# Causal masking in an attention kernel: token-ordered keys, and clearing by GpSimd in place of mask matmuls

## The edit

Keys now lie in token order, the same on all cores, without padding, so the padding masks go away. In the diagonal tile of entry e a row is later than a query if its place, less 16 times the core's number, is above the query's place in its unit. For entries 0 to 11 the diagonal mask matmul stays. From entry 12 on the diagonal tile is exponentiated unmasked, and GpSimd multiplies its 128x512 exponentials by a table of ones and zeros; the weighted matmul of that tile and the VectorE instruction that first reads it wait for this. GpSimd's loads for the late groups and the first two weight slices are issued between the clears, batch by batch; the 16 pieces of those weight slices come one every four batches, from batch 940 on, in place of all at once.

```diff
+FIRST_ONE = 12
+def ones_upto(e):
+    return e - FIRST_ONE + 1
+LATE_END = WINDOW_0 + (NGROUP - NEARLY - 1) * WINDOW + VALUES_AT + 1
...
-        diagneg, padneg = masks[:, 0:512], masks[:, 512:1024]
+        diagneg, diagone = masks[:, 0:512], masks[:, 512:1024]
...
                     for i, j in enumerate(tiles):
                         to = big[BUF["scores", b]][:, i * 512:(i + 1) * 512]
-                        masks = [m for m, on in ((padneg, j == 0), (diagneg, j == e)) if on]
                         ins = t.matmul(to, key_tile(j), qr[:, 4096 + e * 512:4096 + (e + 1) * 512],
-                                       start=True, stop=not masks)
-                        for m in masks:
-                            ins = t.matmul(to, ident[:], m[:], start=False, stop=m is masks[-1])
+                                       start=True, stop=j < e or e >= FIRST_ONE)
+                        if j == e and e < FIRST_ONE:
+                            ins = t.matmul(to, ident[:], diagneg, start=False, stop=True)
...
                 def weighted(b):
+                    if e in tiles and e >= FIRST_ONE:
+                        t.wait_ge(g_one, ones_upto(e))
...
                 def add_quad(n):
                     v.wait_ge(a_exp, first + 2 * i + 2)
+                    if SUMS[k][0] >= FIRST_ONE and first + 2 * i + 2 == FIRST_BATCH[SUMS[k][0] + 1]:
+                        v.wait_ge(g_one, ones_upto(SUMS[k][0]))
...
                 def end_sum(n):
                     v.wait_ge(a_exp, last_batch(k) + 1)
+                    if e >= FIRST_ONE and last_batch(k) + 1 == FIRST_BATCH[e + 1]:
+                        v.wait_ge(g_one, ones_upto(e))
...
-                for jq in range(2, 4 * (NGROUP - NEARLY)):
+                for jq in range(2, NL):
                     load_late(jq)
-                g.wait_ge(p_vq, 4 * (NGROUP - NEARLY))
-                load_slice(0)
-                load_slice(1)
+                def clear_later(e):
+                    b = FIRST_BATCH[e + 1] - 1
+                    tile = u_t(b, 1, len(BATCHES[b][1]) - 1)
+                    if e == FIRST_ONE:
+                        g.wait_ge(c_mask, 16)
+                    g.wait_ge(a_exp, b + 1)
+                    g.tensor_tensor(tile, tile, diagone, OP.mult).then_inc(g_one, 1)
+                for b, (e, tiles) in enumerate(BATCHES):
+                    if e in tiles and e >= FIRST_ONE:
+                        clear_later(e)
+                    k, o = late_tick(b)
+                    if NEARLY <= k < NGROUP and o in VALUE_AT and VALUE_AT[o] % 8 == 7:
+                        jq = 4 * (k - NEARLY) + VALUE_AT[o] // 8 + NL
+                        if jq < 4 * (NGROUP - NEARLY):
+                            load_late(jq)
+                    piece = (b - LATE_END) // 4
+                    if b >= LATE_END and (b - LATE_END) % 4 == 0 and piece < 16:
+                        if piece == 0:
+                            g.wait_ge(p_vq, 4 * (NGROUP - NEARLY))
+                        load_piece(piece // 8, piece % 8)
...
-        pad = np.where((key >= 16 * i) & (key < 112), MASKED, 0.0) + 0.0 * col
+        later = key - 16 * i > col % 16
+        diag = np.concatenate([np.where(later, MASKED, 0.0), np.where(later, 0.0, 1.0)], axis=1)
```

More of the change, by code:

```diff
@@ L199 @@
 EARLY_QUARTER = {2 + (29 * j) // 16: j for j in range(4 * NEARLY)}
[L202 to L214, removed]
 def build_nc():
@@ L228, in build_nc @@
     ident_in = nc.dram_tensor("identc", [128, 128], BF16, kind="ExternalInput").ap()
-    diag_in = nc.dram_tensor("diagc", [128, 512], BF16, kind="ExternalInput").ap()
-    pad_in = nc.dram_tensor("padc", [128, 512], BF16, kind="ExternalInput").ap()
+    diag_in = nc.dram_tensor("diagc", [128, 1024], BF16, kind="ExternalInput").ap()
     out_d = nc.dram_tensor("out", [1024, D], F32, kind="ExternalOutput").ap()
@@ L379, in build_nc @@
         with semstack:
-            c_setup, g_const = sem("c_setup"), sem("g_const")
+            c_setup, g_const, g_one = sem("c_setup"), sem("g_const"), sem("g_one")
             c_xo = [sem(f"c_xo{i}") for i in range(4)]
@@ L590, in scores @@
                         t.wait_ge(a_q, 64)
-                        t.wait_ge(c_mask, 32)
+                        t.wait_ge(c_mask, 16)
                     if b == 1:
@@ L1215, in load_late, with load_piece @@
                         c_xl[jq % NL], 16)
+                def load_piece(n, p):
+                    src = woh if n < 8 else wbh
+                    g.dma_start(ws[n % 3][:, p * 2048:(p + 1) * 2048],
+                                src[n % 8][:, p * 2048:(p + 1) * 2048]).then_inc(c_w[n % 3], 16)
                 def load_slice(n):
-                    src = woh if n < 8 else wbh
                     for p in range(8):
-                        g.dma_start(ws[n % 3][:, p * 2048:(p + 1) * 2048],
-                                    src[n % 8][:, p * 2048:(p + 1) * 2048]).then_inc(c_w[n % 3], 16)
+                        load_piece(n, p)
                 def load_bias(n):
@@ L1285, in sp @@
                 s.wait_ge(d_as, 32 * NEARLY)
-                s.dma_start(diagneg[:], diag_in).then_inc(c_mask, 16)
-                s.dma_start(padneg[:], pad_in).then_inc(c_mask, 16)
+                s.dma_start(masks[:], diag_in).then_inc(c_mask, 16)
                 for k in range(NGROUP - NEARLY):
@@ L1363 @@
     key, col = np.arange(128)[:, None], np.arange(512)[None, :]
-    diag = np.ascontiguousarray(np.where(key - 112 > col % 16, MASKED, 0.0).astype(bf))
     if not _NC_CACHE:
@@ L1371 @@
     in_maps = []
+    xt = np.ascontiguousarray(
+        x.reshape(NGROUP, 512, NCHUNK, 128).transpose(0, 3, 2, 1).reshape(NGROUP, 128, NCHUNK * 512))
     for i in range(8):
-        xp = np.zeros((512, 16, D), np.float32)
-        for p, u in enumerate(core_layout(i)):
-            if u is not None:
-                xp[p] = xu[u]
-        xt = np.ascontiguousarray(
-            xp.reshape(NGROUP, 512, NCHUNK, 128).transpose(0, 3, 2, 1).reshape(NGROUP, 128, NCHUNK * 512))
-        pad = np.where((key >= 16 * i) & (key < 112), MASKED, 0.0) + 0.0 * col
+        later = key - 16 * i > col % 16
+        diag = np.concatenate([np.where(later, MASKED, 0.0), np.where(later, 0.0, 1.0)], axis=1)
         in_maps.append({
@@ L1382 @@
             "woh": woh, "wbh": wbh, "bbase": bbase, "wra": wra, "bflat": bflat, "identc": ident,
-            "diagc": diag, "padc": np.ascontiguousarray(pad.astype(bf)),
+            "diagc": np.ascontiguousarray(diag.astype(bf)),
         })
```

## The program it belongs to

```python
q = (x @ wq).reshape(B, T, N_HEADS, HEAD_DIM)
k = x @ wk
v = x @ wv
scores = jnp.einsum('bqhd,bkd->bhqk', q, k) * scale
causal = jnp.tril(jnp.ones((T, T), dtype=bool))
scores = jnp.where(causal[None, None], scores, -jnp.inf)
probs = jax.nn.softmax(scores.astype(jnp.float32), axis=-1).astype(x.dtype)
out = jnp.einsum('bhqk,bkd->bqhd', probs, v).reshape(B, T, C)
return out @ wo
```

## Where the time went without the edit

| what | value |
|---|---|
| time, median of 3 | 2806.64 us |
| profiled execution: time / span of the slowest core | 2806.66 / 2805.1 us |
| spans of the 8 cores | 2785.4 to 2805.1 us |
| TensorE busy | 2683.0 us (96%) |
| VectorE busy | 1552.9 us (55%) |
| ScalarE busy | 1418.0 us (51%) |
| GpSimd busy | 126.6 us (5%) |

### One profiled run, no edit

How to read it: one execution, slowest core, us unless ns; L and a number is a source line. 1 busy time by engine, 2 the same in 40 slices (tenths; PEclk the granted TensorE clock), 3 DMA queues, 4 the chain that set the end, 5 groups by cost and what they waited for, 6 DMA issues and landing times.

```text
span 2805.1 us, 42091 instructions; the slowest of 8 cores (2785.4 to 2805.1 us)
## 1 busy us (share of the span) xinstructions
PE 2683.0 (96%) x13119; PEld 1197.4 (43%) x13119; DVE 1552.9 (55%) x2220; ACT 1418.0 (51%) x1570; POOL 126.6 (5%) x245
## 2 busy tenths in 40 slices
PE   3999999998899999999999999999999998999999
PEld 2444444443343444434343434344444454544444
DVE  6676666765888787777768676642112243312111
ACT  5443333434799999999999999930000022100000
POOL 0000000000000000000000001000100000011000
PEclk8999999999999999999999999999999999999999
DMA  9967767656030303031221202449677679399722
GB/s 270 146 112 125 123 112 127 118 103 108 16 61 16 61 16 61 18 59 32 59 41 37 46 16 42 80 82 194 146 171 163 160 183 228 91 175 194 175 77 68
DMA packets 78102, 288.37 MB, mean 103 GB/s; under 512 B 8864, under 2 KB 9120, under 8 KB 62912
## 3 DMA queue, kind: packets, MB, share of 16 engines
q0 software_dynamic: 33616, 176.24, 36.3%
q1 hardware_dynamic: 39664, 92.65, 11.1%
q10 hardware_dynamic: 4608, 16.78, 2.0%
HBM read 426.15 MB, written 33.62 MB: 164 GB/s over the span
## 4 chain that ended last, share of the span: by engine, by line
PE 78%; DMA 7%; DVE 6%; issue 4%; ACT 4%; DVEq 0%; ACTq 0%; SPq 0%; POOL 0%; POOLq 0%
PE big L686 28%; PE big L520 13%; PE bank L617 13%; PE big L603 13%; ACT uring L795 3%; DMA xres<-xown 3%; PE bank L571 2%; DMA qr<-xown 2%; PE big L497 2%; PE big L499 2%; PE bank L562 1%; DMA xres<-x2scr 1%; DMA wq<-wqh 1%; DVE kwork L997 1%; PE big L625 1%
## 5 line engine op out<-in xcount | busy, mean ns | idle before, releaser
L795 ACT ACTIVATE uring<-big,shift 128x1024 bf16<-128x1024 f32 (+1 forms) x1056 | 1087.5, 1124 | 92.9 <-PE big L603 72.5
L603 PE MATMUL big<-qr,KV 128*128 128x512 bf16 x2080 | 632.5, 381 | 18.6 <-ACT uring L795 8.7
L686 PE MATMUL big<-xnT,qr 128*128 128x512 bf16 x2816 | 621.2, 381 | 6.0 <-DVE xsum L1168 6.0
L617 PE MATMUL bank<-uring,KV 128*128 128x512 bf16 x2080 | 605.0, 380 | 21.7 <-DVE praw L1037 20.8
L520 PE MATMUL big<-xnT,wq 128*128 128x512 bf16 x2048 | 458.8, 382 | 12.4 <-DVE xnT L890 7.3
L686 PEld LDWEIGHTS big<-xnT,qr 128*128 128x128 bf16 x2816 | 275.5, 98 | 338.1 <-issue 13.0
L1168 DVE TENSOR_TENSOR xsum<-big,xres 128x512 f32<-128x512 f32 x128 | 88.5, 692 | 559.7 <-PE big L693 215.0
L603 PEld LDWEIGHTS big<-qr,KV 128*128 128x128 bf16 x2080 | 188.4, 98 | 313.6 <-issue 134.6
L617 PEld LDWEIGHTS bank<-uring,KV 128*128 128x128 bf16 x2080 | 201.5, 98 | 276.5 <-issue 41.1
L520 PEld LDWEIGHTS big<-xnT,wq 128*128 128x128 bf16 x2048 | 200.6, 99 | 255.7 <-issue 24.6
L997 DVE TENSOR_TENSOR kwork<-kwork,uring 128x2048 bf16<-128x2048 bf16 x204 | 249.6, 1224 | 65.8 <-ACT uring L795 63.2
(11 more groups left out here) (138 smaller groups left out, 1800.5 us busy)
## 6 DMA issues: line engine op xcount, KB each, us to landing
wq<-wqh POOLq DMA_DIRECT2D x32, 1024.0 KB, 11.3
xnT<-xt POOLq DMA_DIRECT2D x32, 1024.0 KB, 8.7
xnT<-woh POOLq DMA_DIRECT2D x48, 512.0 KB, 22.4
xnT<-wbh POOLq DMA_DIRECT2D x40, 512.0 KB, 25.5
qr<-xown SPq DMA_DIRECT2D x8, 2048.0 KB, 23.2
qr<-xt POOLq DMA_DIRECT2D x16, 1024.0 KB, 10.0
xe<-xt POOLq DMA_DIRECT2D x16, 1024.0 KB, 10.2
xres<-xown SPq DMA_DIRECT2D x64, 256.0 KB, 7.9
```

Of the source, the lines that this page charges most:

```text
L603: ins = t.matmul(to, key_tile(j), qr[:, 4096 + e * 512:4096 + (e + 1) * 512], start=True, stop=not masks)
L617: ins = t.matmul(ppv, value_tile(j), u_t(b, 1, i), start=(j == 0), stop=(j == e))
L686: ins = t.matmul(yps[n % NB], raw3[:, tt, c * 128:(c + 1) * 128], ws[s % 3][:, c * 512:(c + 1) * 512], start=(c == 0), stop=(c == 31 and s ...
L795: s.activation(u_t(b, len(tiles)), big[BUF["scores", b]][:, 0:n], AF.Exp, bias=shift[:], scale=SCALE).then_inc(a_exp, 1)
```

## Expected

TensorE was taken to bound the attention stage slightly ahead of ScalarE until about 1700 us, then ScalarE. From 2806.6 us, 15 us for masks came off and 4 us for clears went on: about 2796 us, range 2782 to 2812.

## On the chip

Change in run time: +1.2%.

The change made the kernel slower: 2842.24 us in the median against 2806.87 us, a ratio of 1.0125 (95% interval 1.011 to 1.014), about 35 us. The forecast was 2796 us. The medians are of six runs each; the ratio leaves out one of each (2974.48 and 3271.46 us), which fell in a slower state of the chip.

What follows compares the result with a forecast made beforehand.

Steps and rivals of the forecast that it cites:

- TensorE and ScalarE are nearly level, TensorE slightly the longer side: Attention stage: TensorE 98.96% busy, ScalarE 95.5% from 1400 to 1600 us; TensorE slightly longer until about 1700 us, ScalarE bounds near 1800.
- Masks removed are worth 15 us of 25: Attention stage: 116 mask matmuls removed, 0.22 us each, 25 us in all; about 70% of 21.5 us counted, 15 us won.
- The clear takes 0.43 to 1.22 us: Each GpSimd clear of 128x512 exponentials: bounds taken from VectorE's 0.43 us for that size and 1.22 us for four times it.
- Most clears hide, 4 us for those that don't: 52 clears before weighted matmul and final fold: most hide; 3 us charged for those that don't, 1 us for the last.
- The way to a slower kernel: Clears of 2.5 us or more hold TensorE or VectorE's fold and copy 0.6 us per entry, 31 us: 2822 us; slower 0.16.
- Weight loads spread out cost nothing: Weight loads, now spread out, were claimed to land well before they are read; no time was charged for them.

## Looking back

### Why the prediction was wrong

**The main cause.** GpSimd's 52 clears hold VectorE just when it must fold an entry's exponentials (the last additions of their sum), and behind the fold, in VectorE's fixed order, stands the copy of the weighted sum that TensorE's next entry waits for. With the 116 mask matmuls gone and no clears the attention stage ends 11.9 us earlier than before; with the clears it ends 36.5 us later, so the clears cost 48.4 us, 0.93 us each. Of that, 33.7 us are there even when nobody waits for the clears (the stage ends at 1865.1 us instead of 1831.4), because a clear and a VectorE addition hold each other up: the first steps of the folds took 27.5 us longer with such clears than without any. VectorE's wait adds 13.6 us (1878.7); TensorE's own wait adds nothing (1864.8 with it alone). With the same clears and waits, and only the fold put behind the copy, the kernel took 2808.85 us instead of 2842.24, the stage ended 31.6 us earlier, and TensorE's waits for the copy fell from 30.6 to 1.9 us: the copy behind the fold is where half to two thirds of the cost are made. Half is an estimate: it takes off 7.5 us, as TensorE waits 9.4 us for the copy without clears too, and 1.9 us with the fold behind it.

**TensorE and ScalarE are nearly level, TensorE slightly the longer side.** The busy times of the kernel before bear this out, but it looked at two engines of three. In the page before, nearly all the idle time ahead of the weighted matmuls goes to VectorE's copy:

```profile
L617 PE MATMUL bank<-uring,KV 128*128 128x512 bf16 x2080 | 605.0, 380 | 21.7 <-DVE praw L1037 20.8
```

That copy already came late at times, though VectorE was busy only 72% of the time.

**Masks removed are worth 15 us of 25.** The way was right, the size a little high: without clears, 116 fewer mask matmuls gave 11.9 us at the end of the stage, and a time ratio of 0.9961 (0.9944 to 0.9978), about 11 us. The 64 padding masks alone gave 8.2 us of that, 0.13 us each of the 0.22 us that a mask holds TensorE; the 52 diagonal masks gave 3.7 us, and the time ratios of the two runs overlap. TensorE's waits took back 7.7 us of the rest (33.3 us before and 41.0 us without clears, 700 to 1830 us, median of the cores), most of it for VectorE's copy; where the remainder went was not taken apart.

**The clear takes 0.43 to 1.22 us.** The upper bound was about right: the 52 clears took 1.22 us in the median and 1.36 us in the mean, since VectorE held some of them up. The Trainium skill's "GPSIMD Engine Reference" (section 3.1) has 4497 ns for an addition of 2048 fp32 elements; scaled to 512 elements that is an estimate of 1.1 us, and the trace agrees: the shortest clear took 1.14 us.

**Most clears hide, 4 us for those that don't.** This is the step that failed: the clears cost 48.4 us, not 4. The room was read at one reader of the cleared tile, TensorE's weighted matmul, more than 1.4 us after the exponential. The other reader, VectorE, had next to none: in the kernel before, its additions stood waiting for the exponentials 126 times from 900 to 1750 us, so what comes in between delays them at once.

```profile
DVE kwork L997 <- ACT uring L795: 127.1, 126, 2.7
```

In the changed kernel its folds wait 24.2 us for the clears. And a clear was taken to cost only those who wait for it, where most of the cost (33.7 us) is there when nobody waits.

**The way to a slower kernel** was named with the right place (VectorE's fold and copy delayed, 31 us in all), but tied to clears of 2.5 us or more. It happened at a median of 1.22 us, and cost more.

**Weight loads spread out cost nothing.** Right: with the layout and the spread loads alone the kernel took 2797.8 us, less than before, and in the changed kernel's trace no engine waits for a load from 700 to 1800 us.

What stays open: with the fold behind the copy the stage still ends 16.8 us later than without clears. That rest was not taken apart; in that trace TensorE waits from 900 to 1750 us 10.2 us for clears and 4.3 us for folded sums, which come later there. In the kernel where TensorE alone waited for the clears, such a wait (9.8 us) moved nothing, but there it also waited 21.1 us for the copy.

### What to carry to other kernels

When work moves to an idle engine, list every reader of what it writes and read the room at each; then follow the in-order queue of the reader with the least room to what stands behind it, for a small hold there is passed on to whoever waits for the next thing in that queue. An engine that is 72% busy can still be the one that sets the pace once per entry. A move to GpSimd is priced by what it does to VectorE at that moment, and not only by its own duration; and if the hand-over can't be avoided, put the instruction that others wait for ahead of the one that must wait.

### What the runs showed of the hardware

A GpSimd multiply of two SBUF tiles and a VectorE addition of two SBUF tiles hardly ran side by side; the later one was held until the first was nearly done. At 1526.62 us a clear of 1.33 us started and at 1526.85 a 128x2048 addition, which ended at 1529.03: its usual 1.22 us, counted back from there, begin at 1527.81, and the clear ended at 1527.95. The longest such addition took 2.21 us, 0.99 us more than usual (at 778.10 us). The profile shows no wait for this: the instruction is longer. The other way round the clear is held, and took up to 2.0 us:

```profile
1409.06 1.22 DVE L994 TENSOR_TENSOR kwork<-kwork,uring 128x2048 bf16<-128x2048 bf16 x1
1409.28 2.00 POOL L1259 TENSOR_TENSOR uring<-uring,masks 128x512 bf16<-128x512 bf16 x1 [25.83 <-ACT uring L790]
```

VectorE instructions with one input in SBUF were not held. A transposition, and a multiplication of a PSUM bank by an SBUF tile, each ran wholly inside a clear of the changed kernel and took what they take alone (705 and 685 ns in the mean of the kernel before):

```profile
746.99 1.29 POOL L1259 TENSOR_TENSOR uring<-uring,masks 128x512 bf16<-128x512 bf16 x1 [7.21 <-ACT uring L790]
747.18 0.71 DVE L1050 STREAM_TRANSPOSE sinv<-inv 128x512 f32<-128x512 f32 x1
...
824.85 1.68 POOL L1259 TENSOR_TENSOR uring<-uring,masks 128x512 bf16<-128x512 bf16 x1 [8.96 <-ACT uring L790]
825.42 0.68 DVE L952 TENSOR_TENSOR kwork<-bank,kwork 128x512 f32<-128x512 f32 x1
```

VectorE's copy of the weighted sum from PSUM never ran beside a clear in any of these traces, so its 684 ns, with clears and without, say nothing of this. The Trainium skill's "SBUF — State Buffer" (section "Who interferes with whom") says that a VectorE instruction with two SBUF inputs contends with a GpSimd instruction that reads SBUF. The trace agrees: additions of two SBUF tiles were held by up to 0.99 us, the two instructions with one SBUF input by nothing.
